# Joining two head groups' weighted sums and sending all row maxima of a batch at once, with new instruction orders

**Profiler page.** How to read it: one execution, slowest core, us unless ns; L and a number is a source line. 1 busy time by engine, 2 the same in 40 slices (tenths; PEclk the granted TensorE clock), 3 DMA queues, 4 the chain that set the end, 5 groups by cost and what they waited for, 6 DMA issues and landing times.

```text
span 125.3 us, 2736 instructions; the slowest of 8 cores (124.0 to 125.3 us)
## 1 busy us (share of the span) xinstructions
PE 108.9 (87%) x879; PEld 81.7 (65%) x889; DVE 91.4 (73%) x303; ACT 69.0 (55%) x178; POOL 69.8 (56%) x79
## 2 busy tenths in 40 slices
PE   4997996989999999999999999999599899869200
PEld 1346575856568685878768987878488679439100
DVE  5354894599999644948786774969873589888981
ACT  4041351722059399478746848562988977742050
POOL 7999309900195939875753425489369954424000
PEclk9999999999999999999999999999999999999965
DMA  2999916443000530005300000000000001010002
GB/s 57 257 271 270 308 56 147 112 131 100 23 5 12 147 100 7 10 0 158 85 14 7 1 0 0 5 5 0 0 8 3 0 0 47 0 44 0 0 0 84
DMA packets 6032, 7.75 MB, mean 62 GB/s; under 512 B 657, under 2 KB 4865, under 8 KB 6018
## 3 DMA queue, kind: packets, MB, share of 16 engines
q1 hardware_dynamic: 5802, 7.38, 21.9%
q10 hardware_dynamic: 216, 0.20, 0.6%
HBM read 3.79 MB, written 0.52 MB: 34 GB/s over the span
## 4 chain that ended last, share of the span: by engine, by line
PE 54%; DVE 23%; POOL 11%; issue 6%; ACT 3%; DVEq 0%; POOLq 0%; ACTq 0%
DVE mx L1482 7%; PE bank L818 6%; PE bank L742 5%; PE bank L717 5%; PE bank L723 4%; PE bank L511 4%; PE bank L677 3%; PE bank L816 3%; PE bank L543 3%; DVE x_in L1576 3%; PE bank L674 2%; POOL rot_t L1884 2%; PE bank L746 2%; PE bank L579 2%; POOL q_in L1888 2%
## 5 line engine op out<-in xcount | busy, mean ns | idle before, releaser
L1482 DVE TENSOR_REDUCE mx<-bank 128x2 f32<-128x512 f32 (+1 forms) x48 | 30.5, 683 | 8.3 <-PE bank L680 5.0
L1132 ACT ACTIVATE shared<-bank 128x512 f32<-128x512 f32 x48 | 27.2, 598 | 11.3 <-PE bank L717 7.7
L1869 POOL TENSOR_SCALAR_AFFINE_SELECT shared<-shared 128x1024 f32<-128x1024 f32 x16 | 17.6, 1106 | 16.1 <-ACT shared L1132 16.1
L818 PE MATMUL bank<-w_hl,x_hl 128*128 128x256 f32 x96 | 15.6, 281 | 0.0
L677 PE MATMUL bank<-k_st,q_st 128*128 128x512 f32 x32 | 14.1, 459 | 0.0
L717 PE MATMUL bank<-q_st,k_st 128*128 128x256 f32 x64 | 14.1, 317 | 0.0
L818 PEld LDWEIGHTS bank<-w_hl,x_hl 128*128 128x128 f32 x96 | 13.6, 189 | 0.0
L1048 ACT ACTIVATE ve<-mv,eps_t 128x2 f32<-128x2 f32 x16 | 4.7, 295 | 13.9 <-DVE mv L1406 13.8
L742 PE MATMUL bank<-shared,v_aug 128*32 128x256 f32 x128 | 10.5, 391 | 0.0
L1848 POOL MEMSET k_st<- 128x4096 f32 x3 | 10.5, 3513 | 0.0
L816 PE MATMUL bank<-eb_st,ones_r 128*128 128x256 f32 x32 | 9.7, 304 | 0.7 <-POOL x_hl L1926 0.4
(11 more groups left out here) (151 smaller groups left out, 235.9 us busy)
## 6 DMA issues: line engine op xcount, KB each, us to landing
q_st<-hl SPq DMA_DIRECT2D x12, 128.0 KB
k_st<-hl SPq DMA_DIRECT2D x21, 64.0 KB
pack<-params SPq DMA_DIRECT2D x1, 716.0 KB, 11.3
pack<-params SPq DMA_DIRECT2D x1, 513.0 KB, 7.3
x_in<-x SPq DMA_DIRECT2D x2, 256.0 KB, 7.8
pack<-params SPq DMA_DIRECT2D x1, 512.0 KB, 11.8
out<-u_lin SPq DMA_DIRECT2D x4, 128.0 KB, 1.9
pack<-params SPq DMA_DIRECT2D x1, 449.0 KB, 9.4
```

The source lines that it names most:

```text
L818: last = mm(dst, x1_hl[b % 2][:, part, t * P:(t + 1) * P], w_hl[:, w_part, cols], start=False, stop=(part, w_part) == (0, 1))
L1132: run(dst, src, ACT.Exp, scale=SCALE)._wait_ge(b_ready.sem, b_ready.at(s, slot + 1)).then_inc(b_used.sem, 1)
L1482: vec.tensor_reduce(dst, src, AX.X, ALU.max)._wait_ge(a_ready.sem, a_ready.at(b, slot + 1)).then_inc(a_used.sem, 1)
L1869: gp.affine_select(out=blocks, in_=blocks, compare_op=ALU.is_ge, fill=0.0, base=0, pattern=[[0, 2 * G], [1, P]], channel_multiplier=-1)._w ...
```

**Old kernel.**

| What | Before |
|---|---|
| Median of 3 runs | 126.93 us |
| The profiled execution: its time / its span on the slowest core | 126.82 us / 125.3 us |
| TensorE (PE) busy | 108.9 us, 87% |
| VectorE (DVE) busy | 91.4 us, 73% |
| ScalarE (ACT) busy | 69.0 us, 55% |
| GpSimd (POOL) busy | 69.8 us, 56% |
| Chain that ended last, by engine | PE 54%, DVE 23%, POOL 11%, issue 6%, ACT 3% |
| Granted TensorE clock, mean | 0.978 of full |

**Computes.**

```python
x = _layernorm(x + _L0_attn_ref(x, W_q, W_k, W_v, W_o))      # causal linear attention
# _L0_ffn_ref, on that x:
q_in = k_in = rope(x); v_in = x
q, k, v = q_in @ Wq.T + bq, k_in @ Wk.T + bk, v_in @ Wv.T + bv   # 16 heads of 8
scores = einsum('bqhd,bkhd->bhqk', q, k) * scale                 # causal, -inf above
attn = softmax(scores)
x1 = layer_norm(x + (attn @ v) @ out_proj_w.T + out_proj_b)
gates = softmax(x1 @ gate_w.T + gate_b); top_idx = top_k(gates, 2)
moe_out = sum over the two of (x1 @ expert_w.T + expert_b) * gate
out = _layernorm(x + layer_norm(x1 + moe_out))
```

**Modification.** For batches 1 to 3 the maxima of all 16 heads are turned in one pair of transposes, rounded in one copy and written by one DMA, where there were two of each; batch 0 keeps the halves. `weighted` takes several groups, and groups 0 and 1, and 2 and 3, now stand side by side in TensorE's order (the last two of batch 3 apart). The orders of TensorE, ScalarE, VectorE, GpSimd and the DMA queue are new throughout. One of the two filling matmuls of the tail goes.

```diff
+            def all_maxima_rows(b):
+                dst = bass.AP(q_st[b], 0, [[HID * HH * T, 2], [T, HH], [1, T]])
+                sp.dma_start(dst.bitcast(F32), m_all[b % 2][:, :].bitcast(F32))._wait_ge(
+                    m_ready.sem, maxima_count(b)).then_inc(m_all_landed.sem, 16)
...
+            def all_maxima_turned(b):
+                if b + 1 < NB:
+                    pe.wait_ge(v_stored.sem, v_stored.at(b + 1))
+                else:
+                    pe.wait_ge(m_ready.sem, maxima_count(b - 1))
+                for t in range(NT):
+                    last = nc.tensor.transpose(MA[0:H, t * P:(t + 1) * P], mx[b % 2][:, t, :], ident)
+                    if t == 0:
+                        last._wait_ge(a_used.sem, a_used.at(b))
+                last.then_inc(mT_ready.sem, 1)
...
-                if u % HALF == 0:
+                if b > 0 and u == 0:
+                    pe.wait_ge(m_all_landed.sem, m_all_landed.at(b - 1))
+                if b == 0 and u % HALF == 0:
...
-            def weighted(b, c):
+            def weighted(b, *groups):
+                for c in groups:
...
+                    last.then_inc(pv_ready.sem, 1)
...
+            def all_maxima_rounded(b):
+                if b >= 3:
+                    act.wait_ge(m_all_landed.sem, m_all_landed.at(b - 3))
+                run(m_all[b % 2][:, :], MA[0:H, 0:T], ACT.Copy)._wait_ge(
+                    mT_ready.sem, maxima_count(b)).then_inc(m_ready.sem, 1)
```

Parts of the orders. TensorE, batches 0 and 3:

```diff
+            b_unit(0, 2, 0)
+            b_unit(0, 2, 1)
+            weighted(0, 0, 1)
+            a_unit(1, 2, 1)
+            b_unit(0, 2, 2)
...
+            a_unit(3, 3, 1)
+            a_unit(3, 3, 2)
             experts(0, 2)
-            a_unit(3, 2, 0)
-            a_unit(3, 2, 1)
-            maxima_turned(3, 0)
+            all_maxima_turned(3)
             b_unit(2, 3, 1)
             b_unit(2, 3, 2)
...
             logits(2)
+            fill_tail(1)
             b_unit(3, 3, 1)
-            fill_tail(2)
```

VectorE (`norm0(2)` stood behind `maxima(0, 10)`, and `maxima(3, 10)` behind `hits(1)`) and GpSimd:

```diff
+            norm0(2)
             maxima(0, 0)
...
+            maxima(3, 10)
+            maxima(3, 11)
+            combine(0, 2)
             top_two(1)
+            total(0)
...
-            query_constants(1)
             value_constants()
             key_constants(0)
-            bias_constants()
             key_constants(1)
             rotary(1)
+            query_constants(1)
             key_constants(2)
+            bias_constants()
+            query_constants(2)
             rotary(2)
-            query_constants(2)
+            query_constants(3)
+            with_biases(0)
```

More of the change, by code:

```diff
@@ L264, in expert_bank, with maxima_count @@
             return MB if b == 0 or ep % 2 == 0 else SA[0]
+        def maxima_count(b):
+            return 2 + b
         def expert_bank_user(b, ep):
@@ L485, in _ @@
             key_rows(2, 1)
-            maxima_rows(1, 0)
-            maxima_rows(1, 1)
+            expert_bias()
+            all_maxima_rows(1)
             query_rows(3)
@@ L490, in _ @@
             key_rows(3, 1)
[L491 to L494, removed]
+            all_maxima_rows(2)
+            all_maxima_rows(3)
             store(0)
@@ L727, in b_unit @@
                 last.then_inc(b_ready.sem, 1)
-            def weighted(b, c):
[L731 to L748, removed]
+            def weighted(b, *groups):
+                for c in groups:
+                    col = (c % 2) * T
+                    if c == 2:
+                        pe.wait_ge(pv_copied.sem, pv_copied.at(b, 1))
+                    elif c == 0 and b > 0:
+                        pe.wait_ge(ctx_ready.sem, ctx_ready.at(b - 1, 1))
+                    if c == 0:
+                        pe.wait_ge(v_stored.sem, v_stored.at(b))
+                        if b == 0:
+                            pe.wait_ge(b_out_ready.sem, b_out_ready.at(0))
+                    for g in range(G):
+                        h, rows = G * c + g, slice(VW * g, VW * (g + 1))
+                        first = mm(PV[rows, col:col + T], v_aug[b % 3][:, 0, h, :], probs[c % 2][:, 0:3:2, g, :],
+                                   start=True, stop=False)
+                        if g == 0:
+                            first._wait_ge(masked.sem, masked.at(b, c + 1))
+                        last = mm(PV[rows, col + P:col + T], v_aug[b % 3][:, 1, h, :], probs[c % 2][:, 1, g, :],
+                                  start=False, stop=True)
+                    last.then_inc(pv_ready.sem, 1)
             def by_token(b, t):
@@ L837, in _ @@
             values(0)
+            lin_scores(1)
             lin_keys(1)
-            lin_scores(1)
             inputs(1)
@@ L859, in _ @@
             a_unit(0, 3, 1)
+            value_bias_out()
             a_unit(0, 3, 2)
@@ L862, in _ @@
             a_unit(1, 0, 1)
+            maxima_turned(0, 1)
             b_unit(0, 0, 0)
+            a_unit(1, 0, 2)
             b_unit(0, 0, 1)
-            maxima_turned(0, 1)
-            a_unit(1, 0, 2)
+            inputs(2)
             a_unit(1, 1, 0)
-            a_unit(1, 1, 1)
-            inputs(2)
             b_unit(0, 0, 2)
-            a_unit(1, 1, 2)
             b_unit(0, 1, 0)
@@ L875, in _ @@
             b_unit(0, 1, 2)
+            a_unit(1, 1, 1)
+            a_unit(1, 1, 2)
             a_unit(1, 2, 0)
[L877 to L880, removed]
             b_unit(0, 2, 0)
             b_unit(0, 2, 1)
-            weighted(0, 1)
+            weighted(0, 0, 1)
+            a_unit(1, 2, 1)
             b_unit(0, 2, 2)
             b_unit(0, 3, 0)
-            maxima_turned(1, 0)
+            a_unit(1, 2, 2)
             a_unit(1, 3, 0)
             a_unit(1, 3, 1)
+            a_unit(1, 3, 2)
+            values(2)
             b_unit(0, 3, 1)
             b_unit(0, 3, 2)
-            weighted(0, 2)
-            a_unit(1, 3, 2)
             a_unit(2, 0, 0)
-            weighted(0, 3)
-            maxima_turned(1, 1)
             a_unit(2, 0, 1)
+            all_maxima_turned(1)
             a_unit(2, 0, 2)
+            a_unit(2, 1, 0)
+            inputs(3)
+            weighted(0, 2, 3)
+            queries_keys(3)
             by_token(0, 0)
@@ L901, in _ @@
             b_unit(1, 0, 1)
-            inputs(3)
-            a_unit(2, 1, 0)
+            a_unit(2, 1, 1)
+            a_unit(2, 1, 2)
             b_unit(1, 0, 2)
+            b_unit(1, 1, 0)
             context_turned(0)
-            a_unit(2, 1, 1)
-            queries_keys(3)
+            a_unit(2, 2, 0)
+            a_unit(2, 2, 1)
+            values(3)
             output(0)
-            b_unit(1, 1, 0)
-            weighted(1, 0)
             b_unit(1, 1, 1)
             b_unit(1, 1, 2)
-            a_unit(2, 1, 2)
+            a_unit(2, 2, 2)
             b_unit(1, 2, 0)
[L915 to L926, removed]
             a_unit(2, 3, 0)
@@ L929, in _ @@
             a_unit(2, 3, 2)
+            b_unit(1, 2, 1)
+            weighted(1, 0, 1)
             a_unit(3, 0, 0)
-            weighted(1, 2)
-            weighted(1, 3)
+            b_unit(1, 2, 2)
+            b_unit(1, 3, 0)
+            x1_turned(0)
             a_unit(3, 0, 1)
+            all_maxima_turned(2)
+            a_unit(3, 0, 2)
+            b_unit(1, 3, 1)
+            a_unit(3, 1, 0)
+            b_unit(1, 3, 2)
+            a_unit(3, 1, 1)
             logits(0)
-            maxima_turned(2, 1)
+            a_unit(3, 1, 2)
+            weighted(1, 2, 3)
+            a_unit(3, 2, 0)
             b_unit(2, 0, 0)
             b_unit(2, 0, 1)
-            experts(0, 0)
+            by_token(1, 0)
+            by_token(1, 1)
             b_unit(2, 0, 2)
             b_unit(2, 1, 0)
-            by_token(1, 0)
-            by_token(1, 1)
+            a_unit(3, 2, 1)
+            context_turned(1)
             b_unit(2, 1, 1)
+            a_unit(3, 2, 2)
+            output(1)
+            a_unit(3, 3, 0)
             b_unit(2, 1, 2)
-            a_unit(3, 0, 2)
-            context_turned(1)
             b_unit(2, 2, 0)
-            a_unit(3, 1, 0)
-            output(1)
+            experts(0, 0)
             b_unit(2, 2, 1)
-            weighted(2, 0)
+            weighted(2, 0, 1)
             experts(0, 1)
             b_unit(2, 2, 2)
-            weighted(2, 1)
             b_unit(2, 3, 0)
-            a_unit(3, 1, 1)
-            a_unit(3, 1, 2)
+            a_unit(3, 3, 1)
+            a_unit(3, 3, 2)
             experts(0, 2)
-            a_unit(3, 2, 0)
-            a_unit(3, 2, 1)
-            maxima_turned(3, 0)
+            all_maxima_turned(3)
             b_unit(2, 3, 1)
             b_unit(2, 3, 2)
-            a_unit(3, 2, 2)
             x1_turned(1)
             experts(0, 3)
-            a_unit(3, 3, 0)
+            weighted(2, 2, 3)
             logits(1)
-            weighted(2, 2)
-            weighted(2, 3)
             b_unit(3, 0, 0)
-            a_unit(3, 3, 1)
             b_unit(3, 0, 1)
-            a_unit(3, 3, 2)
             by_token(2, 0)
@@ L977, in _ @@
```

(202 more changed lines are left out.)

31 lines of the change are left out of this document (12 added, 19 removed).

**After the run.** New time over old: 1.0054, so slower.

The kernel after takes 127.67 us (median of 22 runs), the kernel before 126.94 us (median of 22). The ratio is 1.0054, with a 95% interval of 1.0035 to 1.0074: slower by about 0.7 us, where 1.0 us less was predicted. The profiled execution of the kernel after took 127.89 us, with a span of 126.4 us on its slowest core, core 4 (core 4 also in the profile before).

A forecast was written before the change was run, and what follows sets the result against it. The prediction took TensorE as the bound from about 37 us. Gains of 0.7 + 0.3 + 0.4 = 1.4 us, less 0.4 us for new waits, left 1.0 us: 125.9 us, range 124.5 to 127.5 us.

The forecast's parts named there:

- TensorE bounds the kernel from 37 us on: From about 37 us TensorE's instructions run almost without a break, while the other engines have slack.
- The hole of 1.44 us at 89 us: TensorE, 80 to 92 us, busy 10.56 of 12 us: VectorE's last batch 3 maxima come late; 0.4 us comes back.
- 0.4 us for new waits: Loss of 0.4 us: second passes wait for all twelve maxima units, group 0's weighted sum for group 1's mask.
- The maxima in one piece save 0.7 us of TensorE: Turning all 16 maxima at once drops three pairs of transposes, each about 0.23 us, so 0.7 us of TensorE time.
- Joining saves about nothing by itself: Joined weighted sums do the same matmuls; side by side they were 0.79 us apart, the next unit 0.81 us.
- The strongest way to be slower: ScalarE's third-group exponentials stall behind the joined sum in each batch, 1.6 us instead of 0.4 us, ending at 127.8 us.
- Batch 2's normalization early, 0.3 us: Moved ahead of batch 0's maxima, it lets TensorE fill the stretch where VectorE's maxima set the pace: 0.3 us.
- the 1.4 us of gains in my sum: Forecast gains before new waits: 0.7 us transposes, 0.3 us batch 2's normalization, 0.4 us of the hole.

**Why the prediction was wrong.**

The main cause of the outcome: the new orders of VectorE, ScalarE and GpSimd made TensorE, which bounds the kernel, wait twice between 65 and 80 us on all eight cores, 0.82 us and 1.36 to 1.40 us, where it had not waited before. With three pieces of VectorE's and GpSimd's work moved (the low part of the expert weights early, batch 0's one-hot rows and gates ahead of three maxima, batch 3's biases late) and all else of the change kept, the time fell to 126.27 us against 127.11 us of the kernel before, ratio 0.9927, where the change alone has 1.0054. So the orders that make these two waits cost about 1.6 us, more than the whole loss (with both intervals, 1.1 to 2.1 us).

- **TensorE bounds the kernel from 37 us on.** Right: taking its waits away is what moved the time.
- **The hole of 1.44 us at 89 us comes from VectorE taking batch 3's last maxima late, and a quarter of it comes back.** The place was right and the size too low: TensorE went from 10.56 to 11.97 busy us of the 12 us from 80 to 92 us. What I didn't ask is where the maxima go. They went into the stretch from 65 to 80 us, in which batch 0's gates stand too. VectorE rose there from 10.34 to 12.59 us of 15, the gates queued behind maxima, and TensorE waited 1.36 us for them. The hole had moved. About half of this wait came from GpSimd: with the low part of the weights early and batch 3's biases moved away from two of the gates' steps, and the maxima left where they were, it fell from 1.40 to 0.69 us. It was gone when the gates went ahead of the maxima too; moving the gates alone was not tried. That the late maxima made the old hole is read from the trace and was not tried by itself.
- **0.4 us for new waits** (the second pass of a batch starts later, and group 0's sum waits for group 1's mask). This is the step that failed. The two waits alone are 2.2 us, and neither is of these two kinds. I had looked for them at the joined sums and at the late send of the maxima, and not where two engines' new orders meet. The first wait needed two things at once: a subtraction of 128x16 that took 1.47 us beside a GpSimd instruction of 2.00 us (0.18 us in the kernel before), and the gates' exponentials placed ahead of a ready copy on ScalarE. With the GpSimd instruction moved alone the ratio was 0.9992; with the copy put first alone, and the subtraction still at 1.47 us, it was 0.9980. Either one gives back about 0.8 us.
- **The maxima in one piece save 0.7 us of TensorE.** Not shown. TensorE was busy for 0.6 us less, but the kernel with the two waits taken away has the same TensorE instructions and was busy for 108.9 us, as long as the kernel before. It was not tried by itself.
- **Joining saves about nothing by itself.** Wrong on both sides. In the old orders joining alone cost 5 us (132.21 us against 127.11 us), since ScalarE waited up to 2.92 us for the buffer that the joined sum frees. In the new orders it saves something: with groups 0 and 1 split in all four batches the ratio went from 0.9927 to 1.0045. On a core without other disturbances about 0.5 us of this is the split of batch 3 and nothing the other three; on other cores one slow transfer issue and a fall of the clock stand beside it, and their share is open. The prediction worked out its nothing from two groups that start 0.79 us apart in the kernel before; another pair there is 0.67 us apart, as nearly all of the kernel after are.
- **The strongest way to be slower: exponentials stall behind the joined sums, 1.6 us.** A real mechanism, as the joined sums in the old orders show. It isn't what made this kernel slower, since the fastest kernel measured (126.27 us) keeps every joined sum. That this way gave 127.8 us, close to the measured 127.67 us, is chance.
- **Batch 2's normalization early, 0.3 us.** The direction was right by the trace. GpSimd's rotary for batch 2 ended at 30.5 us instead of 36.44 us, and VectorE took batch 1's last maximum by 45.82 us instead of 48.46 us. I can't split its worth from the rest. On core 4 some of it was lost at once to a wait of 1.11 us for batch 2's key rows, which was 0.43 us or less on the other cores: the issue of batch 2's three query-row transfers took 2.84 us there and 1.85 us on core 5.

The sum for core 4: from 37 us to batch 3's last transposes TensorE waited 4.74 us after and 2.07 us before (waits of 0.15 us and more), 2.67 us more, and reached them 1.52 us later. So the rest of the change saved 2.67 - 1.52 = 1.15 us there, near the 1.4 us of gains in my sum, and the waits took that and more. This is rough, as the same instruction near 35 us starts up to 1 us earlier or later from core to core. In the tail, which VectorE sets, 0.46 us came back: its product of shares and one-hot rows had taken 0.64 us beside a GpSimd instruction before, and took 0.18 us after. The end is 1.1 us later on this core, and 0.7 us in the medians.

**What to carry to other kernels.**

An order of work that fills a hole on the bounding engine takes the work from somewhere: look at the stretch it moves into, and at what stood in line there on the engine that feeds it. Where VectorE and GpSimd both run, a VectorE instruction of 0.2 us with two SBUF inputs can last until the GpSimd one beside it ends (1.47 us here); put long GpSimd instructions where GpSimd is idle and VectorE has no step that others wait for. And keep an instruction whose input comes late behind those whose inputs are there: the 1.47 us cost 0.8 us in one order of ScalarE and nothing that could be seen in the other. Last, before a difference of under 1 us is given to an edit, compare cores that nothing else disturbed: one slow transfer issue alone made TensorE wait 0.5 to 1.1 us on six of eight cores in one of the kernels here.

**What the runs showed of the hardware.**

- The collisions add up: against the shortest of the same line and shape, VectorE's long instructions (over 0.2 us longer each) hold 3.7 us before, 5.7 us after, and 3.6 us in the kernel with both waits taken away, nearly all the change of its busy time. All of them overlap a GpSimd instruction. No maxima reduction out of PSUM is among them.
- The DMA queue takes time to issue: in the kernel after, batch 2's nine row transfers were issued from 38.20 to 45.02 us on core 4, most of them 0.6 us each, and the scores that need them started at 46.90 us. One issue of the nine took 1.55 us there; on six of the eight cores all nine took about 0.6 us. What makes one slow is not shown.
- Two groups of 16 matmuls with nothing between them start 0.67 us apart in most pairs and 0.71 us in one, in the kernel after; in the kernel before three pairs are 0.79, 0.67 and 0.86 us apart.
